# A two-stage attention and feed-forward kernel: the last block's down products placed among the attention's steps, its slots reordered, and the two sums of squares joined on GpSimd

## The chip, the cores and the metric

The kernel runs on the 8 NeuronCores of one Trainium2 chip. Each core takes 2 of the 16 sequences; nothing is exchanged between cores. The metric is the device time in microseconds of the slowest core. Engine names: PE is TensorE (PEld its weight loads), DVE is VectorE, ACT is ScalarE, POOL is GpSimd, SP is SyncE, which issues all DMAs.

## The reference, cut to what matters

```python
xn = layernorm(x)                                  # x: 16 x 1024 x 256
ct_q, ct_kv = xn @ Wd_q + b, xn @ Wd_kv + b        # 256 -> 128
q = heads(ct_q @ Wu_q + b) + heads(rope(ct_q @ Wq_r + b))   # 16 heads of 16
k = heads(ct_kv @ Wu_k + b) + heads(rope(xn @ Wk_r + b))
v = heads(ct_kv @ Wu_v + b)
s = softmax(q @ k.T / scale) @ v @ Wo + bo
h = gelu(rms_norm(xn) @ ternary(w_up).T)           # 256 -> 1024
y = rms_norm(h) @ ternary(w_down).T                # 1024 -> 256
out = x + s * silu(y)
```

The second rms_norm needs the mean square of h over its 1024 features for each token; as a factor per token it can be applied after the down product.

## The kernel before, in words

**Two stages.** `project` (line 295) works through N = 4 blocks m of 512 tokens, two per sequence. `attend` (line 1373) then runs the attention over both sequences: G_ALL = 8 groups of 4 heads, each of 16 steps, so 128 steps n. A third pass repeats the attention exactly if a range check fails; it doesn't run here. Every engine has its own program, written out by hand as a list of calls; engines meet only in semaphores.

**A block of the projection.** The 1024 hidden features are 8 slots f of 128. In each slot PE makes the up product (`up`, line 615: four matmuls of 512 columns into one of the two HIDDEN banks, so `up(m, f)` waits until DVE has read f - 2). ACT's `hidden` (line 847) reads it three times: Gelu in place (L850), a Square (L859 or L865), a copy to fp16 (L869). DVE's `lower_hidden` (line 1003) makes the remainder of h against that fp16 (L1006) and frees the bank. `down` (line 625) multiplies both fp16 parts with wdn: 8 matmuls of 256 columns per slot, 4 into `shared` and 4 into `sums` (L638), which run half a block late: `first_slots(m)` has down(m - 1, 4 to 7), `second_slots(m)` has down(m, 0 to 3). Around them PE makes the rest of block m's queries, keys and values (`q_rest`, `k_rest`, `values`, line 574 for all of them) and the first part of block m + 1. These take turns in the four PAIR banks, by the order that `pair_uses` (line 381) writes out.

**The mean square.** The squares of slots 0 and 1 start two sums, an even and an odd one (`sq_sum`, 512 tokens each). POOL adds the even slots' squares (`add_squares`, line 1228), DVE the odd ones' (L1014). Each parity has ADDS = 3 additions a block. `sum_of_squares` (line 643) lets PE sum over the partitions: for 4 token groups and 2 parities one matmul with a column of ones (L650; fp32, so two instructions each, 16 in all). DVE scales the result (`mean_square`, L1082), POOL makes `half_scale` from it (`gate_scale`, line 1245), and ACT's `gates` (line 833) takes a Tanh of the down product times that factor (L844); DVE multiplies it in (`gate_products`, L1061).

**The last block, m = 3.** There is no block 4 to prepare. In slots 0 to 3 PE also makes 8 sampled products (`all_sampled`, L168 in `sampled_products`), whose maxima DVE reads (L175); from these come the shifts of the scores (`set_all_negmax`, L181 and L185), which SP stores and loads back into the stacks (`store_shifts` L191, `load_shifts` L200). `last_slots` (line 725) then has up(3, 4 to 7) and down(3, 0 to 6); `last_down_product` and `last_sum` are called from the first step of the attention. DVE copies the finished down product out of PSUM (`copy_last_down`, L1070), since `shared` and `sums` are needed; ACT takes its four Tanh ahead of step LAST_GATES = 6.

**A step of the attention** (`group`, line 1669). PE: `score_products` of step n (four matmuls, L1647), on odd steps of group 0 a sampled product for the second sequence (L168), then `pv(n - 1)` (8 instructions, L1627), which waits for ACT's exponentials of step n - 1, then what `pieces` holds for this step: half an output projection tile (`piece`, L1664). ACT: two Exp of 128 x 1024 (L1784). The scores have three slots, so PE runs about one step ahead. DVE empties the sums every 8 steps (L1807), and gates and adds each projected tile (L1879). `FIRST_PIECE` (line 1469) gives for each (sequence, half of the heads) the step of the first piece and the pace: with pace 4 there is half a tile every second step, with pace 2 one every step. The pieces of (0, 0) are at steps 46 to 76, those of (0, 1) at 78 to 100, of (1, 0) at 103 to 118.

**SP** issues DMAs strictly in order. For block 3, `stores(3)` (line 492) has full q, high q, full k, high k, low q, low k, each behind the wait for its tile, and then the shifts' four stores and eight loads.

Of the kernel before, what the change touches and what calls it, by code (L numbers as in the profile page):

```python
# [204 lines left out]
def build_program(nc, x, pack0, pack1, pack2, buv, wo, bo, wup, wdn, cos, sin, eye16, out):  # L205
# [5 lines left out]
    with ExitStack() as ctx:  # L211
# [3 lines left out]
        def kept(name, shape, dt=F32):  # L215
# [14 lines left out]
        scores16 = Scores(nc, sem, lambda name, shape, dt=F32: fast.enter_context(nc.sbuf_tensor(name, shape, dt)),  # L230
                          False, halves_d, B)

        with ExitStack() as part1:
            def sb(name, shape, dt=F32):
# [9 lines left out]
                "wup": sb("wup_t", [P, KD, F], F16), "wdn": sb("wdn_t", [P, KF, D], F16),  # L244
                "ones": sb("ones_s", [P, P]), "halfs": sb("halfs", [P, 2, NT]), "ln_eps": sb("ln_eps", [P, 2, NT]), "rms_eps": sb("rms_eps", [P, NT]),
                "minus": sb("minus_one", [P, NT]),
# [22 lines left out]
            rest = project(nc, sem, sb, part1, block, B, c, v_ones, gate, half_scale, qk_max, shared, scores, sums, scores16, sources,  # L269
# [25 lines left out]
def project(nc, sem, sb, ctx, block, B, c, v_ones, gate, half_scale, qk_max, shared, scores, sums, sc, sources, wup, wdn, x, early,  # L295
# [12 lines left out]
    h_parts = sb("h_parts", [P, 2, KF, BT], F16)  # L308
# [33 lines left out]
    ms = {k: sb(f"ms_{k}", [P, NT]) for k in ("mean", "rms", "rmse", "r")}  # L342
# [17 lines left out]
    tanh_ready, last_gate_ready = sem("tanh_ready"), sem("last_gate_ready")  # L360
# [18 lines left out]
    UNITS = {0: (0, 1), 1: (2, 3), 2: (4, 5, 6), 3: (7,)}  # L379

    def pair_uses(m, f):

        n = m + 1
        if m == 0 and f in (2, 3):
            return [("v", m, 0), ("v", m, 1)] if f == 2 else [("xT", n, 0), ("xT", n, 1)]
        if f < LAG:
            return [[("qk", m, 4), ("qk", m, 5)],
                    [("qk", m, 6)] + [("ss", m - 1, 0)] * (m > 0) + [("qk", m, 7)],
                    [("xT", n, 0), ("xT", n, 1)] * (n < N),
                    [("v", m, 0), ("v", m, 1)]][f] + [("max", 0, u) for u in UNITS[f]] * (n == N)  # L390
        if n == N:
            return []
# [31 lines left out]
    last_down = rot["q"][:, 0:2]  # L424

# [5 lines left out]
    def products_ended(eng):  # L431
        eng.wait_ge(mm["ss"], N)
# [4 lines left out]
    def vector_ended(eng):  # L437
        eng.wait_ge(rd["up"], KF * N)
        eng.wait_ge(rd["down"], 2 * N)
        eng.wait_ge(rd["ss"], N)  # L440

    def gpsimd_ended(eng):
        eng.wait_ge(ms_step, MS_STEPS * N)
# [12 lines left out]
    def maxima_read(pe):  # L456
        pe.wait_ge(sc.max_free, QT)

# [3 lines left out]
    def last_sum_read(pe):  # L462
        pe.wait_ge(rd["ss"], N)

    def sums_and_values_ready(pe):

        pe.wait_ge(rd["down"], 2 * N)
        pe.wait_ge(rd["v"], NT * N)
        pe.wait_ge(ones_filled, 1)

    def last_gate_multiplied(pool):
        pool.wait_ge(last_gate_ready, 1)

    rest |= {f.__name__: f for f in (products_ended, scalar_ended, vector_ended, gpsimd_ended, stores_ended, probs_free,
                                     maxima_read, hidden_banks_read, last_sum_read, sums_and_values_ready,
                                     last_gate_multiplied)}

    @block.sync
    def _(sp):
# [11 lines left out]

        def stores(n):
            b = n // HB
            for j, name in enumerate("qk"):
                sp.wait_ge(rd["qk"], 8 * n + 6 + 2 * j)
                store("full", name, n, full_d[name][b], full[name])
                sp.wait_ge(high_ready, 2 * n + j + 1)
                store("high", name, n, halves_d[name][b, 0], high(name, b, tokens_of(n)))
            for j, name in enumerate("qk"):
                sp.wait_ge(low_ready, 2 * n + j + 1)  # L500
                store("low", name, n, halves_d[name][b, 1], low[name][:])
# [32 lines left out]
        stores(3)  # L534
        sc.store_shifts(sp, sp.wait_ge, 0)
        for g in range(NG):
            sc.load_shifts(sp, sp.wait_ge, 0, g)

    @block.tensor
    def _(pe):  # L540
# [116 lines left out]
        def all_sampled(m, f):  # L657

            if m == N - 1:
                for u in UNITS[f]:  # L660
                    sampled(u)

        def first_slots(m):
# [7 lines left out]
            all_sampled(m, 0)  # L671
# [7 lines left out]
            all_sampled(m, 1)  # L679
# [7 lines left out]
            elif m + 1 < N:  # L687
                transpose_xn(m + 1)
            all_sampled(m, 2)
# [8 lines left out]
            if m:  # L698
                down(before, 7)
            values(m, 1)  # L700
            all_sampled(m, 3)
# [29 lines left out]
        def last_down_product():  # L731
            down(N - 1, KF - 1)

        def last_sum():
            pe.wait_ge(rd["down"], 2 * N - 1)
            sum_of_squares(N - 1, shared[:])
# [1320 lines left out]
```

## Time and profile before

| what | us |
|---|---|
| median of the runs (3) | 414.71 |
| lowest, highest | 413.56, 416.13 |
| the profiled execution | 416.85 |
| its slowest core, 1: span from first to last instruction | 414.9 |
| spans of the other cores | 409.7 to 413.1 |

All rows of the profile are of core 1 where no other is named. Its span begins with the first instruction, so 1.95 us of the profiled execution lie around it. PE is busy for 92% of the span, ACT for 82%, DVE for 50%, POOL for 30%. A timeline row gives the start, how long the instruction (or run of alike instructions) took, and in brackets how long the engine sat idle before it and who released it; matmuls overlap, so what one costs is read from the distance between starts.

### The profile page before, as it was taken

The page shows a single profiled execution, that of the slowest core. Times are in us where ns is not written, and L with a number is a line of the kernel's source. Part 1 is how long each engine was busy: PE and PEld are TensorE (multiplying, and loading weights), DVE is VectorE, ACT ScalarE, POOL GpSimd, SP SyncE. Part 2 cuts the span into 40 slices and gives each one's busy share as a digit, 9 for nine tenths or more (in the row PEclk, how much of TensorE's full clock was granted, in tenths as well). Part 3 has the DMA queues.
Part 4 walks back from the last instruction along what each step waited for, and adds up shares of the span by engine and source line. Part 5 has one row for each costly group of instructions (what it writes and reads, how often), then busy time and mean ns, then how long its engine had stood idle before and what let it go on. Part 6 is the DMA issues. An engine that isn't in the chain of part 4 may idle for free.

```text
span 414.9 us, 6623 instructions; the slowest of 8 cores (409.7 to 414.9 us)
## 1 busy us (share of the span) xinstructions
PE 380.0 (92%) x2478; PEld 149.3 (36%) x2478; DVE 206.4 (50%) x341; ACT 339.0 (82%) x426; POOL 122.5 (30%) x113
## 2 busy tenths in 40 slices
PE   8878999999999699898889899999999999999991
PEld 8534656656656371111111122222222222223241
DVE  3779987877786732320002620123641243745664
ACT  2449887687646377999999999999999999999940
POOL 5047977957636317100530000000000350000002
PEclk9999999999999798999999999999999999999997
DMA  7955213433622101003204105005005314011103
GB/s 170 243 167 178 78 51 129 119 110 129 148 83 107 51 3 46 6 2 65 92 1 102 27 9 121 1 13 112 8 15 111 105 18 135 0 20 33 27 1 108
DMA packets 24438, 30.52 MB, mean 74 GB/s; under 512 B 5104, under 2 KB 17200, under 8 KB 24400
## 3 DMA queue, kind: packets, MB, share of 16 engines
q1 hardware_dynamic: 24400, 30.04, 27.0%
q8 instruction: 21, 0.34, 0.4%
q14 instruction: 17, 0.14, 0.1%
HBM read 15.50 MB, written 10.55 MB: 63 GB/s over the span
## 4 chain that ended last, share of the span: by engine, by line
PE 61%; ACT 23%; issue 7%; DVE 5%; DMA 1%; POOL 1%; SPq 0%; POOLq 0%; DVEq 0%; ACTq 0%
ACT probs L1784 22%; PE sums L1627 20%; PE scores L574 15%; PE scores L1647 8%; PE shared L1664 6%; PE shared L638 4%; PE sums L638 3%; PE scores L650 1%; DMA x_s<-in_x 1%; PE shared L168 1%; PE scores L568 1%; DVE maxima L175 1%; DVE raw L1807 1%; PE scores L558 1%; ACT xn L781 1%
## 5 line engine op out<-in xcount | busy, mean ns | idle before, releaser
L1784 ACT ACTIVATE probs<-scores 128x1024 f32<-128x1024 f32 x256 | 240.6, 1065 | 5.6 <-PE scores L1647 3.5
L1627 PE MATMUL sums<-probs,v_ones 128*32 128x512 f32 x1024 | 137.5, 609 | 15.0 <-ACT probs L1784 13.1
L1647 PE MATMUL scores<-stack_q,stack_k 49*128 49x512 f16 x512 | 80.7, 383 | 1.1 <-ACT probs L1784 1.1
L1976 POOL TENSOR_TENSOR gated_bias<-gate_s,bo_s 128x1024 f32<-128x1024 f32 x4 | 9.5, 2365 | 146.8 <-DMA x_r<-in_x 146.4
L850 ACT ACTIVATE scores<-scores 128x512 f32<-128x512 f32 x32 | 18.8, 587 | 39.0 <-PE scores L574 38.9
L1807 DVE COPY raw<-sums 128x512 f32<-128x512 f32 x16 | 11.1, 692 | 75.3 <-PE sums L1627 75.3
L1627 PEld LDWEIGHTS sums<-probs,v_ones 128*32 128x32 f32 x1024 | 20.5, 108 | 74.5 <-ACT probs L1784 72.8
L1879 DVE TENSOR_TENSOR gated<-shared,gate_s 128x256 f32<-128x256 f32 x28 | 11.8, 422 | 58.4 <-PE shared L1664 58.4
L1647 PEld LDWEIGHTS scores<-stack_q,stack_k 49*128 49x128 f16 x512 | 16.3, 94 | 67.5 <-ACT probs L1784 54.7
L574 PE MATMUL scores<-yT,wup_t 128*128 128x512 f16 x128 | 33.6, 387 | 2.5 <-DVE rot_q L1027 2.5
L1664 PEld LDWEIGHTS shared<-wo_s,o 128*128 128x128 f32 (+1 forms) x112 | 16.6, 188 | 46.9 <-issue 42.8
L574 PE MATMUL scores<-xT,pack 128*128 128x512 f32 x60 | 28.0, 597 | 1.8 <-DVE xT L995 1.8
L1829 DVE RECIPROCAL den_s<-den_s 128x256 f32<-128x256 f32 (+1 forms) x16 | 28.0, 1752 | 0.6
L1664 PE MATMUL shared<-wo_s,o 128*128 128x128 f32 (+1 forms) x112 | 27.3, 326 | 0.0
L1006 DVE TENSOR_TENSOR h_parts<-scores,h_parts 128x512 f16<-128x512 f32 x32 | 21.8, 685 | 10.3 <-ACT h_parts L869 10.0
L574 PE MATMUL scores<-ct,pack 128*128 128x512 f32 x48 | 24.3, 598 | 0.0
L638 PE MATMUL shared<-wdn_t,h_parts 128*128 128x256 f16 x128 | 20.6, 287 | 3.4 <-DVE gate_s L1061 3.4
L1994 POOL TENSOR_TENSOR x_r<-x_r,probs 128x512 f32<-128x512 f32 x3 | 3.8, 1267 | 67.0 <-DVE probs L1866 67.0
L638 PE MATMUL sums<-wdn_t,h_parts 128*128 128x256 f16 x128 | 20.2, 282 | 0.0
L574 PEld LDWEIGHTS scores<-yT,wup_t 128*128 128x128 f16 x128 | 12.5, 100 | 19.1 <-issue 10.1
L869 ACT CAST h_parts<-scores 128x512 f16<-128x512 f32 x32 | 18.6, 580 | 0.0
L638 PEld LDWEIGHTS shared<-wdn_t,h_parts 128*128 128x128 f16 x128 | 12.8, 102 | 15.5 <-issue 8.4
(157 smaller groups left out, 450.7 us busy)
## 6 DMA issues: line engine op xcount, KB each, us to landing
stack_q<-q_halves SPq DMA_DIRECT2D x48, 64.0 KB, 2.2
stack_k<-k_halves SPq DMA_DIRECT2D x48, 64.0 KB, 2.2
q_full<-rot_q SPq DMA_DIRECT2D x4, 512.0 KB, 4.0
k_full<-rot_k SPq DMA_DIRECT2D x4, 512.0 KB, 3.2
x_r<-in_x SPq DMA_DIRECT2D x4, 512.0 KB, 4.6
out<-x_r SPq DMA_DIRECT2D x8, 256.0 KB, 2.8
den_s<-raw SPq DMA_DIRECT2D x28, 64.0 KB, 2.3
o<-raw SPq DMA_DIRECT2D x28, 64.0 KB, 2.3
```

Of the source, the lines that this page charges most:

```text
L574: last = nc.tensor.matmul(out, w, m, start=(j == 0), stop=(j == len(pairs) - 1))
L638: last = nc.tensor.matmul(out, h_parts[:, i, f, t * P:(t + 1) * P], c["wdn"][:, f], start=(f == 0 and i == 0 and t % 2 == 0), stop=(f == K ...
L850: nc.scalar.activation(h, h, ACT.Gelu).then_inc(gelu_done, 1)
L869: nc.scalar.copy(h_parts[:, 0, f], h).then_inc(hhi_ready, 1)
L1006: nc.vector.tensor_tensor(h_parts[:, 1, f], region("up", m, f), h_parts[:, 0, f], ALU.subtract).then_inc(rd["up"], 1)
L1627: last = nc.tensor.matmul(sums[32 * j:32 * j + 32], v_ones[:, b, s % KT, g * GH + j], probs[:, s % 2, j], start=(s % KT == 0), stop=(s % K ...
L1647: mm = nc.tensor.matmul(scores[:, slot(G, s, i), r], sc.stack["k"][rows, g, col, s % KT * P:(s % KT + 1) * P], sc.stack["q"][rows, g, col, ...
L1664: mm = nc.tensor.matmul(projected[:, columns], o[rows, k, t * P:(t + 1) * P], wo_s[rows, k, columns], start=True, stop=True)
L1784: nc.scalar.activation(probs[:, n % 2, 2 * i:2 * i + 2], scores[:, slot(0, n, i)], ACT.Exp, scale=SCORE_SCALE).then_inc(exp_done, 1)
L1807: nc.vector.tensor_copy(raw[:, G % 2, half * BT:(half + 1) * BT], sums[:]).then_inc(evacuated, 1)
L1829: nc.vector.reciprocal(den[rows, k, at], den[rows, k, at]).then_inc(rden_ready, 1)
L1879: nc.vector.tensor_tensor(to, projected, gate[:, b, t // NT, t % NT], ALU.mult).then_inc(y_free, 1)
```

## The change

- PE's `sum_of_squares` has 4 products in place of 8. POOL's new `join_sums` adds the odd sum onto the even one, at the head of the next block's slots (block 3's own at the end of POOL's `last_slots`). Semaphore counts of the even adds grow by one a block.
- Block 3 has its own `last_slots` on PE, ACT, DVE and POOL, from slot 0. down(2, 4 to 7), the sampled products and block 2's sum stand in slots 0 to 3; the last `k_rest` and both `values` move to slots 4 to 6. It has no down product of its own.
- Those go into the attention: `last_sum`, one matmul a step at steps 16 to 19; `last_down`, 4 matmuls at every second step, 20 to 34 for the first two token groups and 38 to 52 for the others, both into `shared`; two Tanh and a gate product at step 36 and two at 54. wdn, h_parts, the ones and a few small tiles are kept on in memory for it. `copy_last_down` is gone; `gate_scale(3)` comes later on POOL.
- The pieces of (0, 0) go to steps 56 to 71 at pace 2, since they use `shared` too.
- On SP, k's three stores of block 3 come behind the shifts' stores and loads.

```diff
-    LAST_GATES = 6
+    SUM_STEP, DOWN_STEPS, GATE_STEPS = 16, (20, 38), (36, 54)
+    PREPARE_STEP = 5
-    FIRST_PIECE = {(b, 0): ((b * NG + 2) * STEPS + 14, 4) for b in range(B - 1)}
+    FIRST_PIECE = {(b, 0): ((b * NG + 3) * STEPS + 8, 2) for b in range(B - 1)}
...
         # PE, project
-        def sum_of_squares(m, region=None):
-            for parity in range(2):
-                pe.wait_ge(added[parity], ADDS * (m + 1))
-            out = claim("ss", m, 0) if region is None else region
+        def sum_of_squares(m):
+            pe.wait_ge(added[0], (ADDS + 1) * (m + 1))
+            out = claim("ss", m, 0)
             for at in range(NT):
-                for parity in range(2):
-                    last = nc.tensor.matmul(out[:, at:at + 1], sq_sum[m % 2][:, parity, at * P:(at + 1) * P],
-                                            c["ones"][:, 0:1], start=(parity == 0), stop=(parity == 1))
+                last = nc.tensor.matmul(out[:, at:at + 1], sq_sum[m % 2][:, 0, at * P:(at + 1) * P],
+                                        c["ones"][:, 0:1], start=True, stop=True)
             last.then_inc(mm["ss"], 1)
...
         def last_slots(m):
-            for f in range(LAG, KF):
-                up(m, f)
-                for g in {4: (), 5: (0, 1), 6: (2, 3), 7: (4, 5, 6)}[f]:
-                    down(m, g)
+            before = m - 1
+            up(m, 0); q_rest(m, 0); down(before, 4); all_sampled(0)
+            up(m, 1); q_rest(m, 1); down(before, 5); all_sampled(1)
+            up(m, 2); k_rest(m, 0); down(before, 6); all_sampled(2)
+            up(m, 3); all_sampled(3); sum_of_squares(before); down(before, 7)
+            up(m, 4); k_rest(m, 1)
+            up(m, 5); values(m, 0)
+            up(m, 6); values(m, 1)
+            up(m, 7)
...
+        def last_down(pair, f):
+            if f == 0:
+                pe.wait_ge(rd["ss"], N)
+                pe.wait_ge(rd["up"], KF * N)
+                if pair:
+                    pe.wait_ge(rd["down"], 2 * (N - 1) + pair)
+            for t in range(2 * pair, 2 * pair + 2):
+                for i in range(2):
+                    last = nc.tensor.matmul(shared[:, t % 2 * D:(t % 2 + 1) * D], h_parts[:, i, f, t * P:(t + 1) * P],
+                                            c["wdn"][:, f], ...)
...
         # ACT, DVE, POOL, project: the new last_slots
+            hidden(m, 0); hidden(m, 1); upper_heads(m, 0); hidden(m, 2); hidden(m, 3); hidden(m, 4)
+            upper_heads(m, 1); hidden(m, 5); gates(m - 1); hidden(m, 6); hidden(m, 7)
...
+            with_rest(m, 4); lower_hidden(m, 0); all_maxima(0)
+            with_rest(m, 5); lower_hidden(m, 1); all_maxima(1)
+            with_rest(m, 6); lower_hidden(m, 2); all_maxima(2)
+            all_maxima(3); sc.set_all_negmax(nc, dve, 0); lower_hidden(m, 3); mean_square(m - 1)
+            with_rest(m, 7); lower_hidden(m, 4); read_values(m, 0); lower_hidden(m, 5); gate_products(m - 1)
+            read_values(m, 1); lower_hidden(m, 6); lower_hidden(m, 7); largest(m, 0); largest(m, 1)
...
+        def join_sums(m):
+            pool.wait_ge(added[1], ADDS * (m + 1))
+            pool.wait_ge(added[0], (ADDS + 1) * m + ADDS)
+            total = sq_sum[m % 2]
+            nc.gpsimd.tensor_tensor(total[:, 0], total[:, 0], total[:, 1], ALU.add).then_inc(added[0], 1)
...
+            join_sums(m - 1); rotate(m, 1); lower_heads(m, 0); add_squares(m, 2); gate_scale(m - 1)
+            add_squares(m, 4); diagonal_keys(m); lower_heads(m, 1); add_squares(m, 6); join_sums(m)
...
         # PE, attend, group(G), between the scores of step n and pv(n - 1)
+                if not exact and SUM_STEP <= n < SUM_STEP + NT:
+                    rest["last_sum"](n - SUM_STEP)
+                for pair, first in enumerate(DOWN_STEPS):
+                    if not exact and (n - first) % 2 == 0 and first <= n < first + 2 * KF:
+                        rest["last_down"](pair, (n - first) // 2)
```

(Several short calls are set on one line here; in the file each has its own.) The first scores now wait until DVE has read the pair banks (the last value and query sums); before, for the maxima alone. The waits of SP, POOL and DVE ahead of the attention's own loads name the new last instructions of each engine.

## Rows read from the trace of the kernel before

**Rows 1.** the page's chain that ended last: share of the span by engine

```profile
PE 61%; ACT 23%; issue 7%; DVE 5%; DMA 1%; POOL 1%; SPq 0%; POOLq 0%; DVEq 0%; ACTq 0%
```

**Rows 2.** engines by window: us, busy us of each engine, granted clock, DMA, GB/s

```profile
100.00:118.30 18.30, 18.30 (x96) 10.55 (x94) 14.99 (x21) 11.34 (x21) 11.00 (x8) 1.00 0.48 126
142.00:144.00 2.00, 2.00 (x10) 1.24 (x9) 0.84 (x1) 0.00 (x0) 0.00 (x0) 0.50 0.00 0
```

**Rows 3.** timeline of PE in block 3: start, us, instruction, idle before

```profile
117.35 1.03 PE L574 MATMUL scores<-yT,wup_t 128*128 128x512 f16 x4
...
122.53 1.02 PE L574 MATMUL scores<-ct,pack 128*128 128x512 f32 x2
123.39 0.60 PE L638 MATMUL shared<-wdn_t,h_parts 128*128 128x256 f16 x4
...
124.26 1.85 PE L650 MATMUL scores<-ones_s,sq_sum 128*128 128x1 f32 x16
125.97 1.10 PE L574 MATMUL scores<-ct,pack 128*128 128x512 f32 x2
...
134.70 1.89 PE L574 MATMUL scores<-yT,wup_t 128*128 128x512 f16 x8
139.97 1.04 PE L638 MATMUL shared<-wdn_t,h_parts 128*128 128x256 f16 x4 [3.38 <-DVE gate_s L1061]
```

**Rows 4.** timeline of ACT in block 3 and the attention's first steps

```profile
118.41 0.58 ACT L850 ACTIVATE scores<-scores 128x512 f32<-128x512 f32 x1 [3.48 <-PE scores L574]
...
124.31 1.06 ACT L831 CAST q_rows<-rot_q 128x1024 f16<-128x1024 f32 x1
...
135.77 0.58 ACT L850 ACTIVATE scores<-scores 128x512 f32<-128x512 f32 x1 [0.53 <-PE scores L574]
...
137.34 0.61 ACT L850 ACTIVATE scores<-scores 128x512 f32<-128x512 f32 x1
...
148.34 0.58 ACT L850 ACTIVATE scores<-scores 128x512 f32<-128x512 f32 x1 [1.34 <-PE scores L574]
...
151.45 2.80 ACT L1784 ACTIVATE probs<-scores 128x1024 f32<-128x1024 f32 x3
...
166.21 1.71 ACT L844 ACTIVATE gate_s<-rot_q,half_scale 128x256 f32<-128x256 f32 x4
167.81 4.69 ACT L1784 ACTIVATE probs<-scores 128x1024 f32<-128x1024 f32 x5
```

**Rows 5.** timeline of ACT on core 0, the same stretch

```profile
115.77 0.58 ACT L850 ACTIVATE scores<-scores 128x512 f32<-128x512 f32 x1 [3.48 <-PE scores L574]
...
147.55 2.81 ACT L1784 ACTIVATE probs<-scores 128x1024 f32<-128x1024 f32 x3
```

**Rows 6.** ACT's Exp (L1784) by window, each from one Exp's start to another's

```profile
151.45:162.58 11.13, 7.70 (x8) 0.85 0.15 43
...
171.42:186.12 14.70, 14.70 (x17) 1.00 0.00 1
...
182.46:240.94 58.48, 58.48 (x66) 1.00 0.23 51
240.94:302.55 61.61, 60.53 (x65) 1.00 0.20 44
350.79:382.16 31.37, 31.05 (x34) 1.00 0.10 18
```

**Rows 7.** timeline of DVE near 70 us

```profile
70.02 1.98 DVE L1014 TENSOR_TENSOR gate_s<-gate_s,sq 128x512 f32<-128x512 f32 x1
```

**Rows 8.** DVE's additions of squares (L1014): ns least, median, most

```profile
L1014 DVE TENSOR_TENSOR gate_s<-gate_s,sq x6: 673/730/1977, 70.0 to 150.7; 128x512 f32<-128x512 f32 x6
```

**Rows 9.** timeline of POOL, blocks 1 and 3

```profile
69.31 2.14 POOL L1268 TENSOR_TENSOR low_k<-rot_k,high_k 128x1024 f16<-128x1024 f32 x1
...
118.92 1.28 POOL L1242 TENSOR_TENSOR rot_k<-rot_k 128x512 f32<-128x512 f32 x1 [3.29 <-DVE rot_k L1027]
```

**Rows 10.** timeline of SP's queue: the shift loads

```profile
143.05 4.85 SPq L200 DMA_DIRECT2D stack_q<-negmax  x8
```

More of the change, by code:

```diff
@@ L268, in build_program @@
             }
-            rest = project(nc, sem, sb, part1, block, B, c, v_ones, gate, half_scale, qk_max, shared, scores, sums, scores16, sources,
+            rest = project(nc, sem, sb, kept_on, part1, block, B, c, v_ones, gate, half_scale, qk_max, shared, scores, sums, scores16, sources,
                            wup, wdn, x, early, halves_d, full_d)
@@ L292, in _, with project @@
             sp.wait_ge(finished["out_stored"], out_stores(B))
-def project(nc, sem, sb, ctx, block, B, c, v_ones, gate, half_scale, qk_max, shared, scores, sums, sc, sources, wup, wdn, x, early,
+def project(nc, sem, sb, kept_on, ctx, block, B, c, v_ones, gate, half_scale, qk_max, shared, scores, sums, sc, sources, wup, wdn, x, early,
             halves_d, full_d):
@@ L385, in pair_uses @@
             return [("v", m, 0), ("v", m, 1)] if f == 2 else [("xT", n, 0), ("xT", n, 1)]
+        if n == N:
+            return [(kind, m, i) for kind, i in LAST_USES[f]] + [("max", 0, u) for u in UNITS.get(f, ())] + [
+                ("ss", m - 1, 0)] * (f == 3)
         if f < LAG:
@@ L697, in first_slots @@
             values(m, 0)
[L698 to L699 removed]
+            down(before, 7)
             values(m, 1)
[L701 removed]
         def second_slots(m):
@@ L725, in last_slots, with last_sum @@
         def last_slots(m):
-            for f in range(LAG, KF):
-                up(m, f)
-                for g in {4: (), 5: (0, 1), 6: (2, 3), 7: (4, 5, 6)}[f]:
-                    down(m, g)
[L731 to L736, printed above, removed]
+            before = m - 1
+            up(m, 0)
+            q_rest(m, 0)
+            down(before, 4)
+            all_sampled(0)
+            up(m, 1)
+            q_rest(m, 1)
+            down(before, 5)
+            all_sampled(1)
+            up(m, 2)
+            k_rest(m, 0)
+            down(before, 6)
+            all_sampled(2)
+            up(m, 3)
+            all_sampled(3)
+            sum_of_squares(before)
+            down(before, 7)
+            up(m, 4)
+            k_rest(m, 1)
+            up(m, 5)
+            values(m, 0)
+            up(m, 6)
+            values(m, 1)
+            up(m, 7)
+        def last_sum(at):
+            if at == 0:
+                pe.wait_ge(sc.max_free, 2 * QT)
+                pe.wait_ge(added[0], (ADDS + 1) * N)
+            last = nc.tensor.matmul(shared[:, at:at + 1], sq_sum[(N - 1) % 2][:, 0, at * P:(at + 1) * P],
+                                    c["ones"][:, 0:1], start=True, stop=True)
+            if at == NT - 1:
+                last.then_inc(mm["ss"], 1)
+        def last_down(pair, f):
[7 more added lines that the diff above has]
+                    last = nc.tensor.matmul(shared[:, t % 2 * D:(t % 2 + 1) * D], h_parts[:, i, f, t * P:(t + 1) * P],
+                                            c["wdn"][:, f], start=(f == 0 and i == 0 and t % 2 == 0),
+                                            stop=(f == KF - 1 and i == 1), skip_group_check=True)
+            if f == KF - 1:
+                last.then_inc(mm["down"], 1)
+        rest["last_sum"], rest["last_down"] = last_sum, last_down
         pe.wait_ge(filled, 1)
@@ L912, in _ @@
         read_first_yT(0)
-        for m in range(N):
+        for m in range(N - 1):
             slots(m)
+        last_slots(N - 1)
         want_table(ACT.Exp, 1)
-        rest["last_gates"] = lambda: gates(N - 1)
+        rest["last_gates"] = last_gates
     @block.vector
@@ L1185, in _ @@
             with_angles(0, i)
-        for m in range(N):
+        for m in range(N - 1):
             first_slots(m)
@@ L1316, in _ @@
         rotate(0, 0)
-        for m in range(N):
+        for m in range(N - 1):
             slots(m)
-        gate_scale(N - 1)
+        last_slots(N - 1)
+        rest["gate_scale"] = gate_scale
     return rest
@@ L1776, in program @@
             for n in range(G_ALL * STEPS):
-                if not exact and n == LAST_GATES:
-                    rest["last_gates"]()
+                if not exact and n in GATE_STEPS:
+                    rest["last_gates"](GATE_STEPS.index(n))
                 for i in range(2):
@@ L1987, in program @@
                 rest["stores_ended"](pool)
-                for b in range(B):
+                rest["gate_scale"](B * HB - 1)
+            for b in range(B):
+                if not exact:
                     finish_gates(b)
-            for b in range(B):
                 add_bias(b)
```

236 lines of the change are left out of this document (140 added, 96 removed).

## The prediction

> **What bounds the kernel now.** I read the chain that ended last first, then the engines by window, then the timelines of PE and ACT where one stage passes into the other, and last the Exp by window. The chain gives PE most of the span and ACT a quarter of it [rows 1]. In the projection it is PE: over 18.3 us of blocks 2 and 3 it is busy without a gap, while DVE and ACT have slack [rows 2]. In the attention it is ACT: between its first steps and the first output pieces, 32 steps of two Exp take 58.48 us, all of it busy, 1.83 us a step [rows 6]. Between the two lies a stretch that neither fills. In block 3, up(3, 0) starts at 117.35 and up(3, 4) at 134.70; then PE sits idle for 3.38 us until DVE's gate product, and comes back at the half clock [rows 3]: the granted clock is 0.50 in the stretch shown, which is 1.2 of 2.4 GHz [rows 2]. ACT waits for PE in slots 6 and 7, loads its table and begins Exp at 151.45, 33.04 us after block 3's first Gelu at 118.41 [rows 4]. The first four steps then take 11.13 us at a mean clock of 0.85, against 4 x 1.83 = 7.31 us at the later pace, so 3.82 us are lost there [rows 6].
>
> **The sums of squares in blocks 1 and 2.** The 16 instructions of L650 cost PE from 124.26 to 125.97, 1.71 us [rows 3]. Half of them go: 0.86 us each in the blocks 1 and 2, where PE is the bound. **-1.7 us.** What was added to POOL is one addition a block, which can start when DVE's last odd addition has ended; ahead of POOL's rotation there is an idle time of 3.29 us [rows 9], where 1.3 us (an operation of the same size, same row) fits. Bounds: nothing gained if the join is late, 1.7 if it is not; I take 1.7.
>
> **The last block.** Slots 0 to 3 lose two `values`, one `k_rest` and half a sum. A rest costs 0.86 us (122.53 to 123.39) [rows 3]; I put a `values` at the same, since it streams as many fp32 columns. So up(3, 0) to up(3, 4) comes to 17.35 - 2 x 0.86 - 0.86 - 0.86 = 13.91 us, PE-bound as before, and Gelu 4 starts as much behind Gelu 0. From there PE has 1.7 us of work a slot, and ACT has more: a slot costs it 1.57 us (135.77 to 137.34), the copy of the k heads 1.06, four Tanh 1.60 (166.21 to 167.81), and from the last Gelu to the first Exp, the table's load among it, 3.11 us (148.34 to 151.45) [rows 4]. All of them follow on each other: three slots 4.71, 1.06, 1.60, 3.11, in sum 10.48. First Exp at 13.91 + 10.48 = 24.39 us behind the first Gelu, against 33.04: **-8.6 us**. On core 0, which stood 31.78 us (115.77 to 147.55) [rows 5], it would be -7.4. What could be late in its place: DVE's queue, in which the last k rest stands behind eight maxima, the shifts and an addition of squares, and ACT's k copy waits for it; and the shifts' way through SP. That way grows no longer, since block 3's k stores are moved behind it. They wait for four stores and eight loads, whose issue alone takes 4.85 us [rows 10], beside the 10.48 us of the four last slots; the next to ask for them is DVE's preparation at step 5, with the maxima of the second sequence behind it, and SP's own loads of Wo, wanted at step 56.
>
> **A rule on POOL's added work.** An addition of squares on DVE, median 0.73 us [rows 8], took 1.98 us at 70.02 while POOL made low_k from 69.31 to 71.45 [rows 7, 9]. The Trainium skill, GPSIMD Engine Reference, section Specifications, says that GpSimd shares its SBUF interfaces with VectorE and that they contend for DVE instructions with two SBUF inputs; those additions are of that kind, so the trace agrees. By the rule every join could hold one of them for another 1.3 us; by the rows none does in blocks 1 and 2, since a join starts behind the last odd addition. With the two of block 3 that can meet POOL held as well, the sum would be 2.5 us less of a gain; without, as below.
>
> **The attention's first steps.** The last down product, the copies and the last sum no longer stand between the scores of step 0 and pv(0). But PE has little to do between its last up product and pv(0), so I expect the half clock to come again about there. Bounds: none of the 3.82 us saved, or all. I take half: **-1.8 us**.
>
> **The down products among the steps.** 16 steps get 4 matmuls of 256 columns, half of the 0.87 us (123.39 to 124.26) of a slot [rows 3], so 0.44 us, between the scores and pv, where PE waits for ACT. Sampled products of a like size stand there at odd steps of group 0: 8 steps with four of them took 14.70 us, 8 of the plain 32 take 14.62 [rows 6], so 0.02 us each. From the other side the nearest row is an output piece, which stands behind pv: 32 steps with 16 pieces at pace 4 took 61.61, against 58.48, 0.196 us each [rows 6]. I take the first, since it has the place: 16 x 0.02 = **+0.3 us**; the other end is +3.1, and the low end 0. The four matmuls of the last sum are one a step, and smaller. The Tanh are ACT's own time at step 6 before and at 36 and 54 after, four in all in either case: 0. The waits that come with it (PE at steps 16, 20, 38 and 56, ACT at 36 and 54, each with that engine's whole queue behind it) name work that ends a step or more ahead, so 1.83 us cover them; without that cover each would cost up to the 0.7 us of a DVE operation.
>
> **The pieces at pace 2.** In 16 steps with 16 pieces the pace is 31.37 us, against 29.24 for 16 plain steps, 0.133 each [rows 6]. 16 x (0.133 - 0.196) = **-1.0 us**.
>
> **Sum.** -1.7 - 8.6 - 1.8 + 0.3 - 1.0 = -12.8 us on the profiled execution's 416.85: 404.0. That execution is 2.1 us over the median of the runs, and its core 1 lost 1.26 us more in block 3 than core 0 did; with core 0's term the sum is -11.6. From the median of 414.71 I take off the middle of the two, 12.2: **402.5 us**.
>
> **Rivals.**
> 1. *DVE is the bound of the last slots, not ACT.* For it: its queue is in order, and two additions of squares there can meet POOL's operations, 1.25 us each. Against: DVE's work in these slots is less than ACT's. 402.5 + 2.5 = 405.0.
> 2. *The down products cost what a piece costs.* For it: both keep PE from the next scores. Against: the place ahead of pv. +2.8: 405.3.
> 3. *The change doesn't do what its words say:* the join comes late, PE waits and blocks 1 and 2 keep their length. Against: the idle time on POOL. +1.7: 404.2.
> 4. *Slower than before: PE stays at the half clock in the attention.* PE's thin work from slot 4 on lets the clock fall, and a step at that level loses about 3.82 / 4 = 0.96 us. The first steps as forecast hold some two of them; from 13 more on, 12.2 us are gone, and a whole group at that level, with the next one's first steps, would give some 416. Against: in all rows of later steps the clock is 1.00 [rows 6], and PE has more to do per step at the half clock, not less.
>
> Better than forecast: the first steps lose nothing, -2, and the low end is 399.5 with a last block 1 us shorter than worked out.
>
> **How the numbers follow.** Forecast (400 to 404) 0.60; rival 1 0.13; rival 2 0.12; rival 3 0.07; rival 4 0.02; better 0.06. The range of 399.5 to 407.0 takes in rivals 1 to 3, one at a time or 3 with another, and leaves rival 4 and sums of several out. One per cent, 4.1 us, is about what a measurement of this kernel tells from no change: faster (under 410.6) 0.95, same 0.03 (several rivals together with part of rival 4), slower 0.02.
>
> **What would show it.** Right: L650 x8 in 0.86 us and up(3, 0) some 1.7 us earlier; no idle PE before a down product in block 3; first Exp 24 to 25 us behind block 3's first Gelu, with ACT busy throughout from Gelu 4 on; four first steps in 9 to 10 us; steps 20 to 52 at 1.83; steps 56 to 71 at 1.96. Wrong: a gap on ACT ahead of the k copy (rival 1), steps of 2.0 at 20 to 52 (rival 2), PE waiting ahead of L650 (rival 3), the granted clock at 0.50 for more than 7 us in the attention (rival 4).

## The result and the profile after

The changed kernel takes **404.11 us** (median of 4 runs, 403.63 to 404.52), the kernel before 414.56 beside it (4 runs); the ratio is 0.9737, with a 95% interval of 0.9712 to 0.9762. The forecast was 402.5. A few executions ran slower, with the cores of one die at a lower granted clock; they count in the medians given below, not in the ratios. The profiled execution took 403.63 us; its slowest core is 7, with a span of 401.7, and all rows of after are of that core unless another is named. In the chain that ended last, PE has gained about what ACT lost [rows 1]:

```profile
PE 74%; ACT 12%; issue 6%; DVE 4%; DMA 1%; POOL 1%; SPq 0%; ACTq 0%; POOLq 0%; DVEq 0%
```

I cut the span at instructions that both kernels have: the first Gelu of blocks 1, 2 and 3, the first Exp, and the Exp of the steps 4, 16, 54, 78 and 103. First the engines by window, the changed kernel: block 2 (block 1 is like it), block 3 up to the first Exp, steps 0 to 3 (columns: us, then busy us of PE, PEld, DVE, ACT, POOL, each with its instructions, then granted clock, DMA share, GB/s).

```profile
83.98:114.29 30.31, 30.31 (x165) 18.53 (x164) 23.15 (x32) 21.49 (x38) 20.10 (x17) 1.00 0.52 126
114.29:138.44 24.15, 20.24 (x106) 11.21 (x104) 19.12 (x34) 17.83 (x32) 15.02 (x14) 1.00 0.28 81
138.44:148.01 9.57, 8.52 (x42) 1.27 (x42) 3.54 (x4) 7.59 (x9) 1.25 (x1) 0.64 0.29 72
```

The same view of the kernel before, core 1, for blocks 2 and 3:

```profile
87.21:118.41 31.20, 31.20 (x173) 19.45 (x172) 23.16 (x32) 21.48 (x38) 18.73 (x15) 1.00 0.40 120
118.41:151.45 33.04, 29.66 (x169) 18.52 (x168) 21.56 (x35) 18.00 (x33) 14.15 (x12) 0.90 0.19 66
```

A block is 0.89 us shorter, with 8 PE instructions fewer in it (173 to 165), and PE still without a gap. Block 3, up to the first Exp, falls from 33.04 to 24.15; it is 24.14 or 24.15 on all eight cores. Little of that is the clock. Before, the stretch took 31.77 or 31.78 on the six cores with a clock of 0.95, 33.04 on core 1 with 0.90 and 30.10 on core 5, where the clock stayed at 1.00. After, it is 1.00 on cores 5 to 7 and 0.94 to 0.96 on the others, and the time doesn't follow it any more. The first four steps take 9.57 in place of 11.13 [rows 6], at a clock of 0.64; on the cores where the clock falls earlier, in block 3 already, they take 8.4 to 8.7.

PE's timeline shows two of these at the level of instructions:

```profile
58.66 0.95 PE L674 MATMUL scores<-ones_s,sq_sum 128*128 128x1 f32 x8
59.48 1.10 PE L600 MATMUL scores<-ct,pack 128*128 128x512 f32 x2
...
133.14 1.04 PE L600 MATMUL scores<-yT,wup_t 128*128 128x512 f16 x4 [0.69 <-DVE h_parts L1089]
135.96 0.65 PE L1758 MATMUL scores<-stack_q,stack_k 49*128 49x512 f16 x4 [1.78 <-DVE v_ones L1135]
137.89 0.39 PE L1758 MATMUL scores<-stack_q,stack_k 49*128 49x512 f16 x2 [1.28 <-DVE h_parts L1089]
...
141.00 1.94 PE L1738 MATMUL sums<-probs,v_ones 128*32 128x512 f32 x8
```

From 58.66 to 59.48, 0.82 us, goes the sum that took 1.71 before [rows 3], without an idle time ahead of it. The join that this asks of POOL waits for DVE's last odd addition, as here in block 2's timeline, and takes 1.27 us of an idle time that was there [rows 9]:

```profile
113.50 1.27 POOL L1329 TENSOR_TENSOR sq_sum<-sq_sum 128x512 f32<-128x512 f32 x1 [1.99 <-DVE sq_sum L1097]
```

Back on PE: from up(3, 7) at 133.14 on it waits four times, for 0.69, 1.78, 1.28 and, at 139.49, 1.21 us, and then runs the eight instructions of pv(0) in 1.94 us, which take 1.06 later. ACT waits for PE once more, 1.29 us ahead of Gelu 4, and then not again before the first Exp:

```profile
128.08 0.58 ACT L917 ACTIVATE scores<-scores 128x512 f32<-128x512 f32 x1 [1.29 <-PE scores L600]
...
132.25 0.85 ACT L903 ACTIVATE gate_s<-shared,half_scale 128x256 f32<-128x256 f32 x2
...
133.68 0.63 ACT L917 ACTIVATE scores<-scores 128x512 f32<-128x512 f32 x1
...
137.04 1.28 ACT L829 ACT_TABLE_LOAD   x1
...
138.44 2.81 ACT L1898 ACTIVATE probs<-scores 128x1024 f32<-128x1024 f32 x3
```

Gelu 4 starts at 128.08, 13.79 us behind Gelu 0 (114.29), and the first Exp 10.36 us behind it. In between no row of ACT has an idle time.

So far the change gave more than it shows in the end. The Exp by window tell where some of it went: steps 16 to 20, 20 to 34 and 16 to 54 (us, ACT's busy us, clock, DMA):

```profile
170.01:177.52 7.51, 7.48 (x10) 1.00 0.34 57
177.52:203.94 26.42, 26.09 (x29) 1.00 0.19 48
170.01:242.98 72.97, 71.00 (x78) 1.00 0.27 55
```

and before, the same steps:

```profile
186.12:193.37 7.25, 7.25 (x10) 1.00 0.35 59
193.37:219.03 25.66, 25.66 (x30) 1.00 0.19 49
186.12:256.48 70.36, 70.09 (x77) 1.00 0.26 57
```

Steps 16 to 54 are 2.61 us longer, 14 steps of them without a Tanh or a piece 0.76. Behind them little differs: steps 54 to 78 take 45.91 in place of 46.07, steps 78 to 103 take 48.37 in place of 48.24. How the 0.76 come about stands in PE's timeline, and beside it DVE's copy of the sums:

```profile
177.08 0.61 PE L1758 MATMUL scores<-stack_q,stack_k 49*128 49x512 f16 x4
177.62 0.61 PE L794 MATMUL shared<-wdn_t,h_parts 128*128 128x256 f16 x4
...
179.16 0.61 PE L1758 MATMUL scores<-stack_q,stack_k 49*128 49x512 f16 x4
...
180.69 0.61 PE L1758 MATMUL scores<-stack_q,stack_k 49*128 49x512 f16 x4
...
186.63 0.69 DVE L1921 COPY raw<-sums 128x512 f32<-128x512 f32 x1 [10.27 <-PE sums L1738]
187.46 1.07 PE L1738 MATMUL sums<-probs,v_ones 128*32 128x512 f32 x8 [0.37 <-DVE raw L1921]
```

A down slot takes 0.54 us (the next row, pv, starts at 178.16). Two steps with one of them are 3.61 us of work for PE (177.08 to 180.69), and ACT's four Exp for two steps take nearly as much: at 1.83 us a step it asks for 3.66 [rows 6]. Every eighth step PE also has to wait, 0.37 us here, until DVE has emptied the sums. Plain steps make that up, since PE needs 1.53 us for one (179.16 to 180.69) where ACT needs 1.83; these can't, and lose 0.43 us in eight steps (0.76 x 8 / 14), the wait and a little more. The sum of work and wait explains half of it: 4 x 3.61 and about 0.4 are 14.9 us in eight steps, 0.2 over ACT's 14.64. Why the whole wait is lost, no run shows.

### The profile page after: what moved, and what is told of

The parts are those of the page before. It is cut to its first block, busy times and chain, and to the rows that moved or that the text cites. A ratio compares the mean times of both kernels' runs of the same rounds, so it can differ in the third digit from the quotient of the medians.

```text
span 401.7 us, 6574 instructions; the slowest of 8 cores (399.6 to 401.7 us)
## 1 busy us (share of the span) xinstructions
PE 374.6 (93%) x2446; PEld 143.4 (36%) x2446; DVE 203.9 (51%) x340; ACT 339.6 (85%) x426; POOL 127.7 (32%) x117
## 4 chain that ended last, share of the span: by engine, by line
PE 74%; ACT 12%; issue 6%; DVE 4%; DMA 1%; POOL 1%; SPq 0%; ACTq 0%; POOLq 0%; DVEq 0%
PE sums L1738 28%; PE scores L600 15%; PE scores L1758 13%; ACT probs L1898 9%; PE shared L1775 6%; PE shared L664 3%; PE sums L664 3%; PE shared L794 2%; DMA x_s<-in_x 1%; PE shared L168 1%; PE scores L168 1%; DVE raw L1921 1%; PE scores L594 1%; PE scores L674 1%; ACT h_parts L938 1%
## 5 line engine op out<-in xcount | busy, mean ns | idle before, releaser
L2079 POOL TENSOR_TENSOR gate_s<-gate_s,half_scale 128x1024 f32<-128x1024 f32 x4 | 7.5, 1893 | 44.0 <-DVE gate_s L1150 44.0
L600 PEld LDWEIGHTS scores<-yT,wup_t 128*128 128x128 f16 x128 | 12.2, 98 | 18.2 <-issue 7.9
L1343 POOL TENSOR_TENSOR ms_rms<-ms_mean,halfs 128x4 f32<-128x4 f32 x4 | 4.1, 1018 | 45.3 <-DVE ms_mean L1156 45.3
L175 DVE TENSOR_REDUCE maxima<-shared 128x16 f32<-128x512 f32 x8 | 5.5, 693 | 20.1 <-PE shared L168 20.1
```

The source lines that it names most:

```text
L600: last = nc.tensor.matmul(out, w, m, start=(j == 0), stop=(j == len(pairs) - 1))
```

## The experiments

The kernel before took 414.1 to 414.9 us beside each of these, so their times can be set beside the 404.11.

**The down products in odd steps.** In steps 17, 25, 33, 41 and 49 pv waits for the emptied sums. With the down products on odd steps they stand in that wait.

```diff
-    SUM_STEP, DOWN_STEPS, GATE_STEPS = 16, (20, 38), (36, 54)
+    SUM_STEP, DOWN_STEPS, GATE_STEPS = 16, (21, 39), (36, 54)
```

> The down products one step later, at odd steps (21 to 35, 39 to 53), where every eighth step PE waits for the sums to be emptied anyway, as the sampled products of group 0 stand. In the changed kernel the stretch from Exp 16 to Exp 54 takes 73.0 us; the same 38 steps with nothing added are about 71.0 with the four Tanh. Theory 1 (no slack: at even steps two steps of PE are 3.61 us against ACT's 3.62, so the idle 0.37 us for emptying the sums is never made up, four times): the stretch is about 71.5 and the time about 402.6. Rival (amount: every down product costs some 0.13 us for what PE does, wherever it stands ahead of pv): the stretch stays at 73.0 and the time at 404.1.

Measured: 402.18 us, ratio to before 0.9696 (0.9672 to 0.9721), and 71.28 us for steps 16 to 54 on core 7. The Exp of that stretch, then PE and DVE where the sums are emptied (weight loads left out):

```profile
168.96:240.24 71.28, 70.16 (x77) 1.00 0.26 54
```

```profile
184.96 0.60 PE L1758 MATMUL scores<-stack_q,stack_k 49*128 49x512 f16 x4
185.09 0.69 DVE L1921 COPY raw<-sums 128x512 f32<-128x512 f32 x1 [9.78 <-PE sums L1738]
185.49 0.61 PE L794 MATMUL shared<-wdn_t,h_parts 128*128 128x256 f16 x4
186.03 1.07 PE L1738 MATMUL sums<-probs,v_ones 128*32 128x512 f32 x8
```

The same work, one step later, is 1.7 us cheaper. The down slot at 185.49 lies beside DVE's copy, and pv at 186.03 has no idle time in its row. In the changed kernel the first Exp of steps 21, 27, 35, 43 and 51 starts 0.14 us behind the end of the one before, from 27 on once in eight steps; here none of them does. So it isn't the amount of work.

**Fewer down products.** Only one slot of eight for each pair, at steps 34 and 52; the kernel leaves out the products of the seven others.

```diff
...
-                    if not exact and (n - first) % 2 == 0 and first <= n < first + 2 * KF:
+                    if not exact and (n - first) % 2 == 0 and n == first + 2 * (KF - 1):
```

> Leaves out seven of the eight feature slots of the last block's down product (steps 20 to 32 and 38 to 50); only the products of steps 34 and 52 are left. Gives the price of the products as they stand. Theory 1 and the rival of e1 alike: the stretch from Exp 16 to Exp 54 falls from 73.0 to about 71.2. If it stays at 73.0, something else in these steps costs the time (the last sum, the Tanh, other transfers).

Measured, in a single run: 401.85 us, steps 16 to 54 71.40. Leaving out fourteen of the sixteen slots brings no more than moving all sixteen to odd steps (71.28): there they cost next to nothing.

**The down products behind pv.** In the changed kernel they stand ahead of pv. Here they come behind it, where the pieces are.

```diff
-                for pair, first in enumerate(DOWN_STEPS):
-                    ...
                 if n:
                     pv(n - 1)
+                for pair, first in enumerate(DOWN_STEPS):
+                    ...
```

> The same down products at the same even steps, but behind pv, where the output pieces stand. By the place (what stands behind pv keeps PE from the next scores, while what stands ahead of it falls into PE's wait for the Exp): 16 products of 0.54 us cost more than a piece's 0.196 each, some 0.3, so the stretch from Exp 16 to Exp 54 grows from 73.0 to 75 or 76 and the time to about 406.5. If the place is worth nothing, 73.0 and 404.1.

Measured: 407.02 us, ratio 0.982 (0.9784 to 0.9855). The Exp of steps 16 to 54, core 6, then ACT and PE in one such step:

```profile
170.85:246.85 76.00, 71.72 (x78) 1.00 0.25 52
```

```profile
183.47 0.61 PE L794 MATMUL shared<-wdn_t,h_parts 128*128 128x256 f16 x4
...
184.44 3.77 ACT L1898 ACTIVATE probs<-scores 128x1024 f32<-128x1024 f32 x4 [0.19 <-PE scores L1758]
```

Behind pv they delay the next scores, and ACT now waits at each of them. One slot has three prices. Steps 20 to 34 hold seven slots: without them (in the kernel with one for each pair) these steps take 25.56 us, with them 25.68 on odd steps, 26.42 on even ones and 27.72 behind pv. That is 0.02, 0.12 and 0.31 us each.

**All pieces ahead of pv.** The opposite move for the output pieces.

```diff
+                if not exact:
+                    for what in pieces.get(n, ()):
+                        piece(*what)
                 if n:
                     pv(n - 1)
...
-                for what in pieces.get(n, ()):
-                    piece(*what)
+                if exact:
+                    for what in pieces.get(n, ()):
+                        piece(*what)
```

> The output pieces ahead of pv in their steps, where the down products stand; steps and paces as they are. By the place: at pace 3 (steps 78 to 100, two pieces in three steps) PE has 5.5 us of work in three steps of ACT's 5.43, so their 0.18 us each go nearly to 0.03: about -2.4 us. At pace 2 PE needs 1.96 us a step wherever the piece stands, so nothing is won there. Time about 401.7. If the place is worth nothing, 404.1; if a piece ahead of pv makes pv late and so the next Exp, slower than 404.1.

Measured: 403.76 us, ratio 0.9732 (0.9707 to 0.9758), so nothing beside 404.11: the expected 401.7 was missed. The Exp of steps 78 to 103 and 103 to 127, core 5:

```profile
290.03:336.33 46.30, 46.25 (x51) 1.00 0.35 86
336.33:384.65 48.32, 45.72 (x49) 1.00 0.09 17
```

The first stretch gained 2.07 us as expected; the second gave back 1.94 (46.38 in the changed kernel), 1.7 to 2.1 on the eight cores. PE and then DVE there:

```profile
357.12 0.49 PE L1775 MATMUL shared<-wo_s,o 128*128 128x128 f32 x2 [0.60 <-DVE gated L1997]
357.54 1.06 PE L1738 MATMUL sums<-probs,v_ones 128*32 128x512 f32 x8
```

```profile
356.04 0.69 DVE L1925 COPY raw<-sums 128x512 f32<-128x512 f32 x1 [4.05 <-PE sums L1738]
356.65 0.41 DVE L1997 TENSOR_TENSOR gated<-shared,gate_s 128x256 f32<-128x256 f32 x1
```

At pace 2 a piece waits until DVE has read the one before, and DVE is at the sums. Ahead of pv that wait holds up pv: this stretch has four of them, 0.60 to 0.69 us each. Behind pv, in the changed kernel, PE has no idle time ahead of a piece in the same steps.

**The join alone.** The kernel before, with POOL joining the sums (`join_sums` as in the change) and PE multiplying one.

```diff
-                for parity in range(2):
-                    last = nc.tensor.matmul(out[:, at:at + 1], sq_sum[m % 2][:, parity, at * P:(at + 1) * P],
-                                            c["ones"][:, 0:1], start=(parity == 0), stop=(parity == 1))
+                last = nc.tensor.matmul(out[:, at:at + 1], sq_sum[m % 2][:, 0, at * P:(at + 1) * P],
+                                        c["ones"][:, 0:1], start=True, stop=True)
...
```

> The kernel before, with GpSimd joining the two sums of squares and PE multiplying one instead of two; nothing is moved. The theory (PE's products for the sums stand on the path of blocks 1 and 2, half of them falls away): first Gelu to first Gelu 31.20 us -> 30.31 in blocks 1 and 2, so -1.8 for both, and between -0.8 and -1.7 more up to the first Exp, as block 3 also begins after such a sum and the last sum halves; in all 411.0 to 412.2 us beside 414.7. The rival (GpSimd's addition is late or holds up the rotation of k): blocks of 31.0 to 31.6, 414 to 416 us.

Measured: 409.02 us, ratio 0.9883 (0.9855 to 0.9912), two microseconds better than either theory had it. Blocks 1 and 2 took 30.31 and 30.30 and block 3 to the first Exp 30.88 (31.77 on most cores before), as expected; the rest is in the first four steps. Core 2, block 3 and steps 0 to 3:

```profile
114.68:145.56 30.88, 27.50 (x161) 16.96 (x160) 21.56 (x35) 18.00 (x32) 14.64 (x14) 0.94 0.22 71
145.56:154.24 8.68, 8.22 (x62) 2.85 (x60) 2.83 (x5) 7.46 (x9) 6.45 (x7) 1.00 0.14 38
```

and in them PE's last sum, which stands between the scores of step 0 and pv(0), as in the kernel before:

```profile
147.34 1.05 PE L648 MATMUL shared<-ones_s,gate_s 128*128 128x1 f32 x8 [0.46 <-DVE rot_q L1070]
148.33 0.39 PE L1657 MATMUL scores<-stack_q,stack_k 49*128 49x512 f16 x2
...
149.19 1.07 PE L1637 MATMUL sums<-probs,v_ones 128*32 128x512 f32 x8
...
151.72 0.61 PE L1657 MATMUL scores<-stack_q,stack_k 49*128 49x512 f16 x4
```

In the kernel before it is

```profile
153.22 1.95 PE L650 MATMUL shared<-ones_s,gate_s 128*128 128x1 f32 x16 [0.46 <-DVE rot_q L1070]
155.10 0.39 PE L1647 MATMUL scores<-stack_q,stack_k 49*128 49x512 f16 x2
...
155.96 1.72 PE L1627 MATMUL sums<-probs,v_ones 128*32 128x512 f32 x8
...
160.08 0.60 PE L1647 MATMUL scores<-stack_q,stack_k 49*128 49x512 f16 x4
```

The sum takes 1.88 us (153.22 to 155.10) against 0.99. The four steps are 2.45 us shorter (11.13 to 8.68); 0.89 of that are this, and the other 1.56 are the clock, which before fell in block 3 and again in these steps (0.90 and 0.85 as means), and here in block 3 alone. PE's rows show it: pv(0), the next scores and pv(1) take 4.12 us before (155.96 to 160.08) and 2.53 here (149.19 to 151.72), 1.59 less.

**The join undone.** The complement: the changed kernel with two products again.

```diff
+                for parity in range(2):
+                    last = nc.tensor.matmul(out[:, at:at + 1], sq_sum[m % 2][:, parity, at * P:(at + 1) * P],
+                                            c["ones"][:, 0:1], start=(parity == 0), stop=(parity == 1))
-            join_sums(m - 1)
...
```

> The changed kernel with the join undone: PE multiplies both sums of squares again, 16 instructions in each of blocks 1, 2 and 3 and eight more at steps 16 to 19; the last block's new order and the down products in the attention stay. If the new order by itself sets what the attention's first steps lose, they stay at 8.4 to 9.6 us: blocks 1 and 2 back at 31.20 us (+1.8), the last block at 25.0 (+0.86), steps 16 to 20 up to 0.5 longer, 406.7 to 407.3 us; the join is then worth about 2.7 us here, and half of what it brought alone was the half clock. If the join is what keeps the half clock out of these steps: 11 us there, 408.5 to 409.5.

Measured: 407.07 us, ratio 0.9831 (0.9813 to 0.985): blocks 31.21 and 31.20, block 3 25.03, steps 0 to 3 8.5 to 9.8 on the eight cores, steps 16 to 54 73.74. The first theory holds, but for the last sum: twice the products in these full steps cost 0.77 us (steps 16 to 20 take 8.28, against 7.51), not up to 0.5. The join is worth 3.0 us here and 5.1 alone; the 1.56 us of the clock that it won alone it doesn't win here, where the last block's order leaves PE idle ahead of the attention with the join and without it.

**Pieces at another place and pace, alone.** The kernel before, with the pieces of (0, 0) at steps 56 to 71.

```diff
-    FIRST_PIECE = {(b, 0): ((b * NG + 2) * STEPS + 14, 4) for b in range(B - 1)}
+    FIRST_PIECE = {(b, 0): ((b * NG + 3) * STEPS + 8, 2) for b in range(B - 1)}
```

> The kernel before, with the pieces of the first projection begun 26 steps later and one to a step instead of one to two steps; nothing else. The theory (in a step that has a piece, PE's slack is used up once, and the second half-product of a step costs 0.133 us and not 0.196): -0.9 to -1.0 us, 413.7 to 413.9 beside 414.7. The rival (the pieces have a price of their own, wherever they stand): no change, within 0.3 us.

Measured: 413.06 us beside 414.17, ratio 0.9981 (0.9962 to 1.0), which alone would not tell it from nothing. The windows do: on every core steps 16 to 54 take 69.47 to 69.50 (70.36 before), 54 to 78 46.05 (46.07), 78 to 103 48.37 (48.24); -0.8 us in all.

**Thin gates.** Is it ACT that bounds the last slots? Block 2's four Tanh, which stand in them, get one column of 256; the kernel leaves the others out.

```diff
+                width = 1 if m == N - 2 else D
-                nc.scalar.activation(gate[:, m // HB, m % HB, t], DOWN[...], ACT.Tanh, ...
+                nc.scalar.activation(gate[:, m // HB, m % HB, t, 0:width], DOWN[...], ACT.Tanh, ...
```

> The changed kernel, with the four Tanh of block 2's gates in the last block one column wide instead of 256; the other 255 columns of these gates are left out. If ScalarE is the bound of the last slots, first Gelu of block 3 to first Exp falls from 24.14 us by the four shortened Tanh, some 0.6 to 0.8 us, to 23.3 to 23.6, and the time to 403.4. If VectorE or PE bounds these slots (the first rival of the prediction), the stretch stays within 0.2 us and the time at 404.1.

Measured: 402.79 us, ratio 0.9726 (0.9691 to 0.9761); first Gelu to first Exp 23.29 on all cores, 0.85 less. ACT's timeline on core 0:

```profile
132.06 0.43 ACT L904 ACTIVATE gate_s<-shared,half_scale 128x1 f32<-128x1 f32 x2
...
132.64 0.64 ACT L918 ACTIVATE scores<-scores 128x512 f32<-128x512 f32 x1
```

The four Tanh went from 1.43 us (132.25 to 133.68) to 0.58 (132.06 to 132.64), and all of the 0.85 arrives at the first Exp. ACT is the bound.

**A busy PE.** Eighteen products whose results nobody reads, in the time in which PE waited.

```diff
             up(m, 7)
+            pe.wait_ge(rd["qk"], 8 * N)
+            for i in range(8):
+                nc.tensor.matmul(region("qk", m, 7), h_parts[:, 0, 0, 0:P], h_parts[:, 0, 0], start=True, stop=True)
...
                 if not exact and n == 0:
+                    rest["shared_read"](pe)
+                    rest["keep_going"](5)
                     score_products(1, 0)
+                    rest["keep_going"](5)
```

> The changed kernel with 18 products added, whose results nobody reads: eight of 512 columns behind the last up product of block 3, five ahead of the first scores of step 1 and five behind them. They stand in time in which PE is idle. If the 9.6 us of the first four steps come from the granted clock of 0.5 to 0.6 that follows the idle time of PE, the clock stays nearer to 1 and the four steps take 7.4 to 8.2 us: -1.2 to -2.0 us, 402.1 to 402.9. The rival (the idle time isn't what lowers the clock, or the products themselves stand in the way): 9.0 to 11 us for the four steps, 404 to 405.5 us.

Measured: 401.53 us, ratio 0.9705 (0.968 to 0.9729). First Gelu to first Exp stays at 24.14 to 24.15, and the four steps take 7.26 us on all eight cores, at the full clock (Exp by window, core 0):

```profile
138.82:146.08 7.26, 7.26 (x8) 1.00 0.42 84
```

That is ACT's own pace. The Trainium skill, TensorE: Matmul & The Clock Gate, Part 1, says that the slow level is the default and that activity releases it; the trace agrees, with 1.00 here and 0.64 to 0.75 on the eight cores without the products.

**The two placements together.** Down products in odd steps, pieces ahead of pv up to step 102 and behind it from 103 on.

```diff
-    SUM_STEP, DOWN_STEPS, GATE_STEPS = 16, (20, 38), (36, 54)
+    SUM_STEP, DOWN_STEPS, GATE_STEPS = 16, (21, 39), (36, 54)
...
+                early = not exact and n < (G_ALL - 2) * STEPS + 7
+                if early:
+                    for what in pieces.get(n, ()):
+                        piece(*what)
                 if n:
                     pv(n - 1)
...
-                for what in pieces.get(n, ()):
-                    piece(*what)
+                if not early:
+                    for what in pieces.get(n, ()):
+                        piece(*what)
```

> The changed kernel with the down products in odd steps and the pieces ahead of the sums' products up to step 102, behind them in the last two groups. If the gains of the two experiments add up and the loss of the second stays out: steps 16 to 54 71.3 us (from 72.97), 54 to 78 45.6 (from 45.92), 78 to 103 46.3 (from 48.38), 103 to 127 46.4 as it was: -4.1 us, 400.0. If the pieces moved ahead only put off a wait that comes back in any case: 103 to 127 grows to about 48 again, 402.

Measured: 399.89 us, ratio 0.9653 (0.9629 to 0.9678). On core 1, steps 16 to 54, 78 to 103 and 103 to 127 (54 to 78 took 45.60):

```profile
169.67:241.01 71.34, 70.23 (x77) 1.00 0.26 54
...
286.61:332.95 46.34, 46.30 (x52) 1.00 0.35 86
332.95:379.36 46.41, 46.10 (x50) 1.00 0.09 18
```

**All three.** The same with the eighteen products.

> The same with the 18 added products ahead of the attention. If the gains of the three add up: first four steps 7.26 us beside 8.4 to 9.6, the rest as without them, so 1.1 to 2.3 us less than the kernel with the two alone, 397.7 to 398.9. If the half clock only moves to a later stretch as PE now idles less: 399.5 to 400.5, with a clock under 1 in some stretch of the attention.

Measured: **397.98 us**, ratio 0.9601 (0.9578 to 0.9624), 7.26 us for the first four steps on all cores, the later stretches as without the products. The gains add up, and this is the fastest kernel of all that were run.

## Why the prediction was right, and where it wasn't

**The sums of squares** were forecast at -1.7 us and measured at -1.8, with the join in POOL's idle time: in block 3 ahead of the rotation, as the working had it. In block 1 there is no idle time ahead of the join (it starts at 55.28 behind POOL's own work), and the rotation comes a microsecond later; the idle time behind it takes that up. Undoing the join gave the 1.8 back.

**The last block** was forecast at 24.39 us behind the first Gelu and came to 24.14 or 24.15 on all cores: 13.79 for PE's part (13.91 in the working) and 10.36 for ACT's (10.48). That ACT bounds the second part is shown by the thin gates. Rival 1 is out; the wait that was feared on DVE was there in small. Its addition of squares at 133.00 took 0.95 us, against 0.68 at 137.66, and ended 0.55 us behind POOL's operation that ran until 133.40 (k_diag); POOL's low_k, which began at 133.36, took 2.58 us, against 2.12 at 96.41. So the meeting cost the addition 0.27 us where I had allowed 1.25, and off the path. The Trainium skill, GPSIMD Engine Reference, section Specifications, names contention of GpSimd with DVE instructions that have two SBUF inputs; these rows agree.

**The first steps** were forecast at 9.3 us and took 8.4 to 9.6. Half of the 3.82 us (1.91; the sum has 1.8) was a choice between nothing and all, so its being about the right size is luck; but the experiments show that there are two parts. With PE kept busy the steps take 7.26. With the join alone they take 8.68 at the full clock, and with the whole last sum that would be 8.68 + 0.89 = 9.57: so about 2.3 us were the last down product, the copy and the sum in line ahead of pv(0), and 1.6 the half clock. The first part is gone, as forecast; the second came again, with 1.1 to 2.3 us, and is all that is left.

**The step that failed is the price of the down products and the last sum among the steps: +0.3 us forecast, about +2.1 measured.** The 2.61 us of steps 16 to 54 are made up of -0.9 for the pieces that left (their experiment alone), about +1.4 for two pairs of Tanh that left step 6 (steps 4 to 16 are 1.5 us shorter in return, so 0 in sum, as forecast), +0.26 for the last sum (7.51 against 7.25), to which the working gave no price, and the remaining 1.8 for the down products, of which 1.7 go in odd steps. I had read 0.02 us each off the sampled products. These have the same size and the same place ahead of pv, but they stand on odd steps, and there the down products cost 0.02 each too; on the even steps where the change put them it is 0.12. The prediction's list of waits had only those that the change adds; the one that mattered, pv's for the emptied sums, was in the kernel before. Rival 2 named the right term but the wrong mechanism. By it the products hold up the next scores, as a piece does; what they did was to take the slack with which PE makes up a wait that comes every eight steps. Steps of 2.0 at 20 to 52, its mark, are a mean of 1.89 here (26.42 / 14).

**The pieces at pace 2** were forecast at -1.0 and brought -0.8 alone.

**The sum.** The change between the two profiled executions, 13.2 us, is near the working's 12.8 by luck: 2.3 of it stand ahead of the first Gelu (25.8 us into the span on core 1 before, 23.5 on core 7 after), where the change does nothing. Between the medians it is 10.45, against 12.2 forecast, and 404.11 lies a tenth above the 400 to 404 that the forecast named as its own, inside the range of 399.5 to 407.0. The failed step took 1.8 from the gain. Core 0's last block, 31.78, turned out to be the one to go by, as six of the eight cores had it, so the middle of the two took another 0.6 too much off. Some of this came back: the first steps gained 2.2 on the mean of the cores (11.13 to 8.92) where 1.8 were forecast, the last block 7.6 (31.77 to 24.15) where core 0's term had 7.4. Rival 3 and rival 4 didn't come: PE has no idle time ahead of the joined sum, and the clock is 1.00 in all windows behind step 4.

## What to carry to other kernels

In a queue that is worked in order, a small product has no price of its own: here it was nearly free in a step that waits anyway (0.02 of 0.54 us), cost a good part of its length where it delays the next engine (0.31), and in between ate the slack that a rarer wait needs (0.12). So before work is put into a paced loop, look for the longest period of the loop (here eight steps, when the sums are emptied), add up the engine's work and waits over the whole of it, and copy a neighbour's price only if it stands at the same phase. What is moved ahead of a critical instruction takes its waits with it.

## What was not expected of the hardware

A saving in one stage changed the granted clock in a later one. With 24 small instructions fewer on PE in blocks 1 to 3 the join alone also made the attention's first steps run at 1.00 on all eight cores, 1.56 us beyond its own products. What decides whether the clock falls a second time wasn't tried by itself and stays open. And eighteen products for nobody made the changed kernel faster, by a ratio of 0.9705 against 0.9737 to the kernel before; the windows give 1.1 to 2.3 us, the medians 2.6.
